# Routed expert blocks: gate and up weights as the standing operand, turned tokens as the moving one

**Trace summary.** How to read it: one execution, slowest core, us unless ns; L and a number is a source line. 1 busy time by engine, 2 the same in 40 slices (tenths; PEclk the granted TensorE clock), 3 DMA queues, 4 the chain that set the end, 5 groups by cost and what they waited for, 6 DMA issues and landing times. The chain is left out here.

```text
span 2073.3 us, 27455 instructions
## 1 busy us (share of the span) xinstructions
PE 1868.7 (90%) x9242; PEld 1224.6 (59%) x9242; DVE 1355.5 (65%) x2164; ACT 999.4 (48%) x1739; POOL 799.6 (39%) x1065
## 2 busy tenths in 40 slices
PE   7978665899999899999999899999999899999795
PEld 3446444695448555596447655587447665588342
DVE  5766699575563699576654599676754599667311
ACT  1412685363432698363332599264342499365131
POOL 1146177552220177471220167481310157472301
PEclk9989755999999999999999999999999999999898
DMA  6337200000213076210113167210022157310493
GB/s 256 107 101 234 102 0 20 2 2 1 102 46 122 22 256 225 92 37 21 62 71 109 39 224 250 106 42 21 36 97 92 56 185 262 132 42 22 189 374 106
DMA packets 56505, 221.06 MB, mean 107 GB/s; under 512 B 6320, under 2 KB 6320, under 8 KB 48560
## 3 DMA queue, kind: packets, MB, share of 16 engines
q1 hardware_dynamic: 47216, 195.19, 26.9%
q0 software_dynamic: 5120, 16.78, 2.5%
q10 hardware_dynamic: 4032, 7.34, 1.0%
HBM read 179.70 MB, written 39.58 MB: 106 GB/s over the span
## 5 line engine op out<-in xcount | busy, mean ns | idle before, releaser
L2055 POOL TENSOR_TENSOR Y<-Y,HC 128x1024 f32<-128x1024 f32 x116 | 273.7, 2360 | 175.0 <-DVE HC L1424 174.3
L1413 DVE TENSOR_TENSOR_SCAN HS<-DA,ps 128x1024 f32<-128x1024 f32 x128 | 292.4, 2285 | 24.2 <-PE ps L782 13.5
L1795 ACT ACTIVATE DA<-DL,AB,AN 128x511 f32<-128x511 f32 x256 | 193.9, 807 | 14.7 <-DVE HS L1413 13.5
L1036 PE MATMUL ps<-ring,XBT 128*128 128x512 f32 x384 | 188.5, 597 | 0.2 <-ACT XBT L1474 0.2
L558 PE MATMUL ps<-ring,XNT 128*128 128x512 f32 x384 | 178.4, 619 | 9.0 <-PEq L2090 9.0
L1912 ACT ACTIVATE PD<-ps,NMX 128x128 f32<-128x128 f32 (+3 forms) x256 | 134.8, 529 | 99.3 <-DVE NMX L1557 96.7
L1557 DVE TENSOR_REDUCE NMX<-ps 128x1 f32<-128x128 f32 (+3 forms) x256 | 124.5, 488 | 63.7 <-PE ps L874 63.3
L892 PE MATMUL ps<-V,PTD 128*128 128x33 f32 x1280 | 164.1, 261 | 0.0
L892 PEld LDWEIGHTS ps<-V,PTD 128*128 128x128 f32 x1280 | 162.5, 192 | 0.4 <-ACT PTD L914 0.4
L690 PE MATMUL ps<-XNH,tern 128*128 128x512 f32 x352 | 139.6, 397 | 9.2 <-DVE tern L1313 5.5
L1424 DVE TENSOR_TENSOR HC<-HS,ps 128x1024 f32<-128x1024 f32 x120 | 143.3, 1197 | 0.0
(11 more groups left out here) (254 smaller groups left out, 4020.1 us busy)
## 6 DMA issues: line engine op xcount, KB each, us to landing
ring<-experts_dram SPq DMA_DIRECT2D x48, 1024.0 KB, 5.3
tern<-tern_q SPq DMA_DIRECT2D x33, 768.0 KB, 4.3
ring<-experts_dram SPq DMA_DIRECT2D x48, 512.0 KB, 5.5
RAW<-tern_dram SPq DMA_DIRECT2D x22, 768.0 KB, 4.8
XB<-xg SPq DMA_DIRECT2D x42, 256.0 KB, 3.7
yg<-YB SPq DMA_DIRECT2D x42, 256.0 KB, 4.9
ring<-wqkv_dram SPq DMA_DIRECT2D x3, 3072.0 KB, 12.1
tern_q<-tern SPq DMA_DIRECT2D x11, 768.0 KB, 7.0
```

Source lines behind the costliest of these rows:

```text
L1036: last = pe.matmul(ps[:, g_bank(b)], XBT[:, b % 2, k], weights(b)[:, k * C:(k + 1) * C], start=(k == 0), stop=(k == NK - 1), skip_group_ch ...
L1413: v.tensor_tensor_scan(HS[:, q].rearrange("p j t -> p (j t)"), DA[:, q].rearrange("p j t -> p (j t)"), ps[:, 2 * q:2 * q + 2].rearrange("p ...
L1795: s.activation(DA[:, u % 2, jj, 1:T], DL[:, j, 1:T], ACT.Exp, scale=AN[:, j * NS + n:j * NS + n + 1], bias=AB[:, j * NS + n:j * NS + n + 1 ...
L2055: p.tensor_tensor(y, y, HC[:, q], ALU.add).then_inc(c_y, 1)
```

**Old kernel.**

- time, median of 3 runs: 2076.64 us (2075.48 to 2079.7)
- the profiled execution: 2075.01 us, span 2073.3 us
- TensorE (PE) busy: 1868.7 us, 90%
- VectorE (DVE) busy: 1355.5 us, 65%
- ScalarE (ACT) busy: 999.4 us, 48%
- mean granted TensorE clock: 0.942
- gate and up matmuls, L1036 on ring: 384 records, mean 597 ns

**Computes.**

```python
def expert_ffn(x, wg, wu, wd):
    h = jax.nn.silu(x @ wg) * (x @ wu) / SCALING
    return h @ wd
...
for e in range(NR):
    combined = combined + w[..., e:e + 1] * expert_ffn(x, r_gate[e], r_up[e], r_down[e])
```

**Modification.** Gate and up of a block are computed with the weights standing and the turned tokens moving: 16 matmuls of 128x128 by 128 columns instead of 4 of 128x128 by 512. What comes out has the channels of h on partitions and tokens along the row, so HB is what the down matmuls take; the transposes of HB, their copy to HBT, and the semaphores m_t and m_ht go. The down matmuls and the next use of a gate bank wait for m_h; the next write to HB waits for the down matmuls (m_d).

```diff
-            for k in range(k0, k1):
-                last = pe.matmul(ps[:, g_bank(b)], XBT[:, b % 2, k], weights(b)[:, k * C:(k + 1) * C],
-                                 start=(k == 0), stop=(k == NK - 1), skip_group_check=True)
+                    pe.wait_ge(m_h, b - 1)
+
+            for m in range(k0, k1):
+                for k in range(NK):
+                    last = pe.matmul(ps[:, g_bank(b), tile(m)], weights(b)[:, k * C + m * P:k * C + (m + 1) * P],
+                                     XBT[:, b % 2, k], start=(k == 0), stop=(k == NK - 1), skip_group_check=True)
...
-        def pe_block_t(pe, b):
+        def pe_block_down(pe, b):
             pe.wait_ge(m_h, b + 1)
-            for m in range(2):
-                last = pe.transpose(ps[:, g_bank(b), tile(m)], HB[:, b % 2, tile(m)], ident)
-            last.then_inc(m_t, 1)
...
-                last = pe.matmul(ps[:, d_bank(b)], HBT[:, b % 2, m], weights(b)[:, c:c + C],
+                last = pe.matmul(ps[:, d_bank(b)], HB[:, b % 2, tile(m)], weights(b)[:, c:c + C],
                                  start=(m == 0), stop=(m == 1))
...
             if b >= 2:
-                v.wait_ge(m_t, b - 1)
+                v.wait_ge(m_d, b - 1)
             v.tensor_tensor(HB[:, b % 2], EGB[:, b % 2], ps[:, g_bank(b), EI:2 * EI], ALU.mult).then_inc(m_h, 1)
...
-        def block_ht(eng, copy, b):
-            eng.wait_ge(m_t, b + 1)
-            if b >= 2:
-                eng.wait_ge(m_d, b - 1)
-            copy(HBT[:, b % 2], ps[:, g_bank(b), 0:EI].rearrange("p (j t) -> p j t", j=2)).then_inc(m_ht, 1)
```

More of the change, by code:

```diff
@@ L281, in build @@
     HB = at("HB", [P, 2, EI], F32, "arena", 50 * KB)
-    HBT = at("HBT", [P, 2, 2, P], F32, "arena", 52 * KB)
     ETB = at("ETB", [P, 2, EI], F32, "arena", 54 * KB)
@@ L466, in build @@
         m_h = sem("m_h")
-        m_t = sem("m_t")
-        m_ht = sem("m_ht")
         m_d = sem("m_d")
@@ L787, in pe_C_out @@
             if experts:
-                pe.wait_ge(m_ht, NB)
+                pe.wait_ge(m_h, NB)
                 pe_E_down(pe, 2)
@@ L1033, in pe_block_up @@
                 if b >= 2:
-                    pe.wait_ge(m_ht, b - 1)
-            for k in range(k0, k1):
-                last = pe.matmul(ps[:, g_bank(b)], XBT[:, b % 2, k], weights(b)[:, k * C:(k + 1) * C],
-                                 start=(k == 0), stop=(k == NK - 1), skip_group_check=True)
+                    pe.wait_ge(m_h, b - 1)
[3 more added lines that the diff above has]
+                                     XBT[:, b % 2, k], start=(k == 0), stop=(k == NK - 1), skip_group_check=True)
             if k1 == NK:
                 last.then_inc(m_g, 1)
-        def pe_block_t(pe, b):
+        def pe_block_down(pe, b):
             pe.wait_ge(m_h, b + 1)
-            for m in range(2):
-                last = pe.transpose(ps[:, g_bank(b), tile(m)], HB[:, b % 2, tile(m)], ident)
-            last.then_inc(m_t, 1)
-        def pe_block_down(pe, b):
-            pe.wait_ge(m_ht, b + 1)
             pe.wait_ge(dn_loaded[b % w_slots()], 16 * (b // w_slots() + 1))
@@ L1085, in pe_scan @@
                     pe_block_up(pe, n - 1, 2, 3)
-                if down:
-                    pe_block_t(pe, n - 2)
                 if up:
@@ L1110, in pe_experts @@
                     pe_block_up(pe, b, 0, 2)
-                if b:
-                    pe_block_t(pe, b - 1)
                 if b < NB:
@@ L1838, in s_scan @@
                 s_C_decay(s, 2 * m)
-                if done:
-                    block_ht(s, s.copy, n - 2)
                 ub_part(2)
@@ L1848, in s_scan @@
             if experts:
-                block_ht(s, s.copy, NB - 1)
                 block_y(s, s.copy, NB - 1)
@@ L1867, in s_experts @@
                     load_rows(s, b + 3)
-                if b:
-                    block_ht(s, s.copy, b - 1)
                 if b < NB:
```

**Predicted.** TensorE was taken to bound the last stage and VectorE's scans the three scan stages. Terms of -1.4, -0.9 and at most about half a microsecond summed to about -2.8 us: 2073.8 us, between 2069.5 and 2078.5.

**After the run.** Change in run time: -0.2%.

The changed kernel takes 2072.19 us (median of 22 runs, 2070.07 to 2076.86) against 2076.61 us (22 runs, 2073.34 to 2081.5): ratio 0.998, 95% interval 0.9973 to 0.9987, which is 2.7 to 5.6 us. A second comparison on another occasion gave 2073.02 us (12 runs) against 2076.76 us, ratio 0.9982 [0.9971, 0.9993]. One run of the kernel that leaves the transposes of h out took 2755.14 us, at a granted clock of 0.641 where its other eleven had 0.937 to 0.945, and is left out of that kernel's figures.

The account below looks back on a forecast made before the run.

Parts of the forecast that it names:

- A block of the last stage gets 0.10 us shorter: Last stage: matmuls add 0.12 us, transposes of h save 0.22; net -0.10 us a block, -1.4 us over 14 blocks.
- The last block loses the transposes, the copy of h and two handovers between engines, 0.9 us: Last stage's last block: transposes (0.22 us), copy (0.37 us) and two handovers leave the chain to the end, estimated -0.9 us.
- The scan stages give half a microsecond at most: Three scan stages, 42 blocks: VectorE sets the pace; ScalarE loses a wait between decays, at most about half a microsecond gained.
- Slower if the loads of standing weights are not hidden: Gate and up: at 0.15 us a record, 1.2 us more a block, ending near 2130 us; slower was given 0.13.

**Why the prediction was right in its time and off in two sizes.**

The forecast was 2073.8 us, 2.8 us faster, between 2069.5 and 2078.5; measured were 2072.19 us and 4.4 us (2.7 to 5.6).

The main cause is the end of the program, where only expert blocks are left and TensorE sets the pace: with the changed form in that last stage alone the kernel was 2.7 us faster by the ratio (0.9987 [0.9976, 0.9998]; 2.1 us between the medians); with it in the three scan stages alone no difference was found (0.9999 [0.9988, 1.001]). Inside the last stage the greater part lies in its last block.

- *A block of the last stage gets 0.10 us shorter*, since two transposes of h (0.22 us) go and 16 small matmuls cost 0.12 us more than 4 large ones. Right, and a little too good: the 32 records take 3.57 us where the eight before took 3.44 us, and a block recurs every 5.73 instead of 5.81 us, 0.08 us less. The sum also took 14 times the gain, 1.4 us. But TensorE sets the pace only from the third block on, before which it waits 4.03 us for a load of tokens, and the transposes of the last block are counted a second time in the next term. So about 1.0 us is left.
- *The last block loses the transposes, the copy of h and two handovers between engines, 0.9 us.* The mechanism was right and this term was mis-sized: the last block's way from its first gate matmul to its first down matmul fell from 7.04 to 5.29 us, by 1.75 us. The estimate added up durations and left out a queue. In ScalarE's order of work the copy of h stood behind the copy and the store issue of the block before: transposes at 2048.34 us, copy only at 2049.57 us. With that copy alone moved ahead of the two, in the kernel before, the stretch fell to 6.21 us, so the queue was worth 0.83 us; the other 0.92 us, from 6.21 to 5.29, are about what the estimate had named. With the changed form for this one block out of 56 the kernel took 2075.07 us against 2076.8 (0.999 [0.9981, 0.9998]).
- *The scan stages give half a microsecond at most*, because VectorE sets their pace. Right: 91.50 us instead of 91.60 for the same steps of the last scan. What the prediction didn't see is that the slack itself has a price. At the ends of the three scan stages TensorE now waits 2.47 to 2.82 us for VectorE instead of 0.60 to 0.95 us, then gets the lower clock (0.50 to 0.60 of full speed on the mean of the 3 us that follow), and the next step, the first sum of the scan's result y into x, starts up to 0.33 us later. That eats the 0.1 us.
- *Slower if the loads of standing weights are not hidden, since the matmuls the price was read from move an identity and not real data*: they are hidden. 32 matmul records follow each other at 0.112 us (3.57 us / 32), as those with the identity did (0.89 us / 8), though one weight load is recorded with 193 ns on average. The Trainium skill, page "TensorE: Matmul & The Clock Gate", section "Architectural detail: the array is 16× 32×32, not 1× 128×128", says that TensorE's queue can pull weight loads ahead of matmuls in flight. The trace agrees: the weight load for the last block's first gate matmul, which starts at 2046.72 us, is recorded at 2046.30, while the down matmuls of the block before (2045.01 to 2046.89) still run. So the time near 2130 us that this rival was given, without its working, was never in play.

That the sum of 2.8 us comes near what the traces show is in part luck: the last block's term was 0.85 us too small, and those of the blocks (0.4 us) and of the scan stages (0.5 us) too large.

Between the fourth block of the last stage and the last store the profiles show 2.6 us of gain for the changed kernel and 2.7 us with the last stage changed alone; a second profile of the changed kernel shows 2.0 us, as one load of tokens came 0.56 us late. Whether the 4.4 us (3.7 in the second comparison) hold something more stays open: 2.7 us lies at the edge of the first interval and well inside the second. What the profiles add is scatter that the change doesn't explain. In the last stage of all eight, TensorE waits for the load of the third block's tokens. In six of them that wait was 3.90 to 5.06 us, the granted clock stood at 0.50 in a part of the block, and the block lasted 7.34 to 8.48 us. In the two with the shortest waits, 3.62 and 3.78 us, the clock stayed at full speed and the block lasted 5.79 and 5.87 us. Two profiles of the changed kernel itself differ so, 7.42 and 5.79 us. As three of four profiles have the low clock there with the transposes of h in that block, and three of four without, it can't be put down to the change.

**What to carry to other kernels.**

Choosing the standing operand so that a product comes out in the layout in which the next matmul wants it removes a transpose and its copy; where matmuls of 128 columns hide their weight loads, the price is small (0.14 us against 0.22 us saved a block here). Such a change is worth its TensorE time only where TensorE sets the pace, and most where the removed steps lie one behind the other at the end of a chain. There, don't add up durations: look up in the timeline what stands ahead of each step in its engine's queue, as that wait can be as long as the steps themselves.

**What the runs showed of the hardware that was not expected.**

More slack on TensorE was followed by a lower clock. The end of the last scan, TensorE before (start, duration, what ended the wait):

```profile
1777.83 0.39 PE L767 MATMUL ps<-BCS,packb 96*128 96x512 bf16 x1 [0.95 <-DVE HC L1424]
...
1779.51 1.98 PE L1060 MATMUL ps<-ring,HBT 128*128 128x512 f32 x4 [0.46 <-ACT HBT L1480]
```

after:

```profile
1782.15 0.39 PE L764 MATMUL ps<-BCS,packb 96*128 96x512 bf16 x1 [2.82 <-DVE HC L1413]
...
1782.93 3.63 PE L1053 MATMUL ps<-ring,HB 128*128 128x512 f32 x4 [0.39 <-DVE HB L1446]
...
1786.40 1.88 PE L1000 MATMUL ps<-ring,GE 128*128 128x512 f32 x4
```

and two stretches around this place, before and then after (length, then busy us of TensorE, weight loads, VectorE, ScalarE and GpSimd with their instructions, then the granted clock, DMA share and GB/s):

```profile
1774.50:1778.40 3.90, 2.76 (x13) 1.41 (x11) 3.87 (x4) 2.12 (x4) 2.38 (x2) 1.00 0.19 69
1778.60:1781.60 3.00, 2.53 (x7) 1.26 (x8) 3.00 (x2) 0.44 (x2) 1.60 (x1) 1.00 0.02 5
```

```profile
1779.00:1782.80 3.80, 0.72 (x4) 0.19 (x2) 3.77 (x5) 0.12 (x1) 2.27 (x2) 1.00 0.19 71
1783.00:1786.00 3.00, 3.00 (x4) 1.44 (x5) 3.00 (x2) 0.00 (x0) 1.52 (x1) 0.50 0.00 0
```

Before, TensorE was busy 2.76 us of 3.9 us, and the clock stayed at 1.00, 2.4 GHz. After, it was busy 0.72 us of 3.8 us, and in the stretch that followed the granted clock was 0.50, 1.2 GHz: the four down records take 3.63 us instead of 1.98. All four profiles in which the transposes of h are gone from the scan stages (the changed kernel twice, the scan stages alone, the transposes left out) show such a stretch at each of the three scan ends, with a mean clock of 0.50 to 0.60 over the 3 us after the start of the last scan, 12 of 12; the other four show 1.00 at all of theirs. From the last scan's start to the first sum of y into x the changed kernel took 6.37, 6.68 and 6.62 us in the three stages, the kernel before 6.35 to 6.36 us.
